# Two bank sets for the last expert units, two row buffers in turn, a full-shape down product and new orders in the slots

## The edit

- The expert units from slot 34 on (units 54 to 63) use banks 0 to 3 and banks 4 to 7 in turn, and the engines run them in orders of their own.
- The down product always has 128 rows of stationary and moving operand: the third block is padded from 64 to 128 columns with zeros, and the last product contracts 128 rows where it contracted 64. One copy of 384 columns takes the result out, where two copies did.
- Two row buffers are used in turn where there were eight, and only two are cleared; sends and stores wait until a buffer's former rows are read.
- In the slots with attention, the positions product of the routing stands behind the down product, the context product is in two halves around up 0 of the second unit, and VectorE, ScalarE and GpSimd have their steps in new places. One wait of the combination is for an output copy one sequence earlier. ScalarE makes an early Exp.

```diff
+    RP = UT * P
+    U_TAIL = 2 * (B + 2 - LAG)
+    XG = 2
...
-        gh = sb("gh", [P, 2, FK, GSL], bf16)
-        gl = sb("gl", [P, 2, 3, GSL], bf16)
+        gh = sb("gh", [P, 2, FK, RP], bf16)
+        gl = sb("gl", [P, 2, 3, RP], bf16)
...
-        b_even, b_odd, b_mid, b_last = bank[0], bank[1], bank[2], bank[3]
-        up_banks = ((b_even, b_odd), (b_mid, b_last), (b_even, b_odd), (b_mid,))
-        p_xd = b_even
-        p_eo = b_last
+        up_banks = [((bank[i], bank[i + 1]), (bank[i + 2], bank[i + 3]), (bank[i], bank[i + 1]), (bank[i + 2],))
+                    for i in (0, 4)]
+        p_xd = [bank[0], bank[4]]
+        p_eo = [bank[3], bank[7]]
...
+        def bank_set(u):
+            return 1 if u >= U_TAIL and u % 2 == 0 else 0
+        def unit_before(u):
+            if u < U_TAIL:
+                return u - 1
+            return u - 2 if u > U_TAIL else None
...
+                if e == 0 and g >= XG:
+                    for q in range(2):
+                        sp.wait_ge(fetched[q], (g - XG + 1) * GS // 2 * 64)
+                dst = eog[g % XG][e * GSL:(e + 1) * GSL, :]
...
-                if 1 <= s <= NG:
+                if 1 <= s <= XG:
                     clear_rows(s - 1)
...
+                    if b % GS == 0 and gr >= XG:
                         pool.wait_ge(sent[gr % 2], gr // 2 * GS * 4 * 16)
+                        for q in range(4):
+                            pool.wait_ge(xin_loaded[q], (gr - XG + 1) * E // 4 * 32)
                 for k in range(K_TOP):
                     g.indirect_dma_start(
-                        out=xg[gr], out_offset=bass.IndirectOffsetOnAxis(ap=idx[:, b, k, h:h + 1], axis=0),
+                        out=xg[gr % XG], out_offset=bass.IndirectOffsetOnAxis(ap=idx[:, b, k, h:h + 1], axis=0),
...
             for s in range(NSLOT):
                 u = 2 * (s - LAG)
+                tail = u >= U_TAIL
                 if seq(s - SCAT):
                     send(s - SCAT, 0)
+                if tail and seq(s - SCAT):
+                    send(s - SCAT, 1)
                 if seq(s + 1):
                     normalize_q(s + 1)
                 if unit(u):
-                    low_gates(u, 0, 2)
-                if seq(s - SCAT):
+                    low_gates(u, 0, 3)
+                if not tail and seq(s - SCAT):
                     send(s - SCAT, 1)
-                if unit(u):
-                    low_gates(u, 2, 3)
                 if seq(s - 1):
                     first_rstd(s - 1)
                 if 0 <= s < E:
                     split_weights(s)
                 if seq(s - GATH):
-                    fetch(s - GATH)
+                    fetch_ready(s - GATH)
+                    fetch_half(s - GATH, 0)
+                if tail and unit(u + 1):
+                    low_gates(u + 1, 0, 3)
+                if seq(s - GATH):
+                    fetch_half(s - GATH, 1)
                 if seq(s - COMB):
                     second_rstd(s - COMB)
-                if unit(u + 1):
+                if not tail and unit(u + 1):
                     low_gates(u + 1, 0, 3)
...
-                if b > 0:
-                    dve.wait_ge(va, b * 2)
+                if b > 1:
+                    dve.wait_ge(va, b * 2 - 2)
...
-            for s in range(NSLOT):
+            for s in range(B + 2):
...
                 if do_m:
                     gate_step(u, 2)
+                    gate_step(u, 3)
+                    low_part(u + 1)
+                    low_gate(u)
+                if do_y:
+                    state(s)
                 if do_z:
                     top(s - 2)
                     chosen(s - 2)
-                if do_y:
-                    state(s)
-                if do_m:
-                    gate_step(u, 3)
-                    low_part(u + 1)
-                    low_gate(u)
                 if do_w:
                     first_norm(s - 1)
+                if do_m:
+                    gate_step(u + 1, 0)
                 if do_z:
                     slot_rows(s - 2)
+                if do_m:
+                    gate_step(u + 1, 1)
                 if do_v:
                     combine(s - COMB)
                 if do_m:
-                    gate_step(u + 1, 0)
+                    gate_step(u + 1, 2)
                 if do_v:
                     second_norm(s - COMB)
                 if do_m:
-                    gate_step(u + 1, 1)
-                    gate_step(u + 1, 2)
                     gate_step(u + 1, 3)
                     low_gate(u + 1)
                 if unit(u + 2):
                     low_part(u + 2)
...
+            for s in range(B + 2, NSLOT):
+                u, b = 2 * (s - LAG), s - COMB
+                for i in range(2):
+                    if unit(u + i):
+                        gate_step(u + i, 0)
+                    if U_TAIL < u + i <= NU:
+                        low_gate(u + i - 1)
+                    if unit(u + i + 1):
+                        low_part(u + i + 1)
+                    if unit(u + i):
+                        gate_step(u + i, 1)
+                        gate_step(u + i, 2)
+                    if seq(b):
+                        if i:
+                            second_norm(b)
+                        else:
+                            combine(b)
+                    if unit(u + i):
+                        gate_step(u + i, 3)
...
-                a.activation(eo[:, u % 2, 0:2, :].rearrange("p t c -> p (t c)"), p_eo[:, 0:2 * C], ACT.Copy)
-                a.activation(eo[0:REST, u % 2, 2, :], p_eo[0:REST, 2 * C:3 * C], ACT.Copy).then_inc(eo_a, 1)
+                a.activation(eo[:, u % 2, :, :].rearrange("p t c -> p (t c)"), p_eo[bank_set(u)][:, 0:RP], ACT.Copy)\
+                    .then_inc(eo_a, 1)
...
+            act.wait_ge(const_ready, 5)
+            a.activation(warm[:, :], minus_one[:, :], ACT.Exp)
...
+                if do_m:
+                    silu_step(u, 0)
                 if unit(u - 1):
                     rows_out(u - 1)
                 if do_m:
-                    silu_step(u, 0)
+                    high_gate(u, 0)
                     silu_step(u, 1)
-                    high_gate(u, 0)
...
+            for s in range(B + 2, NSLOT):
+                u = 2 * (s - LAG)
+                for i in range(2):
+                    if unit(u + i):
+                        silu_step(u + i, 0)
+                    if U_TAIL < u + i <= NU:
+                        high_gate(u + i - 1, 3)
+                    if unit(u + i + 1):
+                        high_part(u + i + 1)
+                    if unit(u + i):
+                        high_gate(u + i, 0)
+                        silu_step(u + i, 1)
+                        silu_step(u + i, 2)
+                        high_gate(u + i, 1)
+                        high_gate(u + i, 2)
+                    if unit(u + i - 1):
+                        rows_out(u + i - 1)
+                    if unit(u + i):
+                        silu_step(u + i, 3)
+                    if i == 0 and seq(s - NORM):
+                        final_scale(s - NORM)
...
+                before = unit_before(u)
                 pe.wait_ge(xin_loaded[u % 4], (u // 4 + 1) * 32)
-                if u > 0:
-                    pe.wait_ge(silu_a, (u - 1) * FK + 3)
+                if before is None:
+                    pe.wait_ge(xa, n(B - 1, XA, "kz3"))
+                elif before >= 0:
+                    pe.wait_ge(silu_a, before * FK + 3)
...
                 if k == 0:
                     pe.wait_ge(low_v, u + 1)
                     if u < E:
                         pe.wait_ge(w_low, e + 1)
-                    if u > 0:
-                        pe.wait_ge(gate_v, (u - 1) * FK + 3)
+                    if before is None:
+                        pe.wait_ge(zv, n(B - 1, ZV, "prod"))
+                    elif before >= 0:
+                        pe.wait_ge(gate_v, before * FK + 3)
                 elif k == 1:
-                    if u > 0:
-                        pe.wait_ge(gate_v, (u - 1) * FK + 4)
-                        pe.wait_ge(eo_a, u)
+                    if before is None:
+                        pe.wait_ge(ya, B)
+                    elif before >= 0:
+                        pe.wait_ge(gate_v, before * FK + 4)
+                        pe.wait_ge(eo_a, before + 1)
                 else:
...
-                    pe.wait_ge(eo_a, u)
+                if u == 0:
+                    pe.wait_ge(pad_v, 2)
                 for q in range(UT):
-                    m = P if q < 2 else REST
-                    o_ = p_eo[0:m, q * C:(q + 1) * C]
-                    at = slice(q * P, q * P + m)
+                    o_ = p_eo[bank_set(u)][:, q * C:(q + 1) * C]
+                    at = slice(q * P, (q + 1) * P)
...
-                    ins = t.matmul(o_, gh[0:FT, u % 2, 3, at], wl[0:FT, e, w], start=False, stop=True)
+                    ins = t.matmul(o_, gh[:, u % 2, 3, at], wl[:, e, w], start=False, stop=True)
...
```

(107 more changed lines are left out.)

16 lines of the change are left out of this document (6 added, 10 removed).

## The program it belongs to

```python
q_prime = elu(q) + 1.0; k_prime = elu(k) + 1.0            # 16 heads of 8
context = einsum('bhtd,bhtde->bhte', q_prime, cumsum(einsum('bhtd,bhte->bhtde', k_prime, v), axis=2))
norm = einsum('bhtd,bhtd->bht', q_prime, cumsum(k_prime, axis=2))
x = layernorm(x + (context / (norm[..., None] + 1e-6)) @ w_out.T + b_out)
p = softmax(x @ gate_w.T); top 2; capacity = 80 places for each expert and sequence
h1 = einsum('ebcm,emh->ebch', dispatch, w1)               # 128 -> 448
h3 = einsum('ebcm,emh->ebch', dispatch, w3)
expert_out = einsum('ebch,ehm->ebcm', silu(h1) * h3, w2)  # 448 -> 128
x = layernorm(x + combine(expert_out, p))
```

## Where the time went without the edit

| Part of the profile before | value |
|---|---|
| median of the timed runs | 966.96 us |
| the profiled execution's own time, its span | 968.2 us, 966.5 us |
| TensorE matmul, VectorE, ScalarE, GpSimd busy | 770.7 (80%), 547.1 (57%), 538.8 (56%), 527.5 (55%) us |
| TensorE before its first unit transposes, waiting for the input's DMA | 9.2 us |
| HBM written | 41.94 MB |
| from the last down product's first output copy (928.99) to the end of the span | 37.5 us |
| last stretch, each `rows` fetch of GpSimd | 0.94 to 1.02 us, 0.30 between two |

### One profiled run, no edit

The page is one execution under the profiler, slowest core; times in us unless marked ns, Lnnn a source line. Parts: engine busy times, 40 slices in busy tenths (PEclk is TensorE's granted clock), DMA queues, the critical chain, the costliest instruction groups (busy, mean ns, idle before and its releaser), DMA issues. The chain is left out here.

```text
span 966.5 us, 35565 instructions
## 1 busy us (share of the span) xinstructions
PE 770.7 (80%) x14816; PEld 583.8 (60%) x14816; DVE 547.1 (57%) x1927; ACT 538.8 (56%) x1334; POOL 527.5 (55%) x651
## 2 busy tenths in 40 slices
PE   4877775999989989989998998998998866776730
PEld 3756564767767766767776776776776644444420
DVE  2445433646647766756767776676776664334432
ACT  2232323666656766757777777676776664335421
POOL 3244462634446665655666666656666666434455
PEclk7567667989979989989999999999999998789865
DMA  3166767511212222222222222222222212112111
GB/s 93 43 190 180 222 179 220 152 46 39 64 47 64 68 61 63 68 68 57 77 71 68 63 74 68 66 66 65 72 63 62 61 55 59 53 44 57 45 50 49
DMA packets 122067, 77.55 MB, mean 80 GB/s; under 512 B 13106, under 2 KB 117812, under 8 KB 121908
## 3 DMA queue, kind: packets, MB, share of 16 engines
q1 hardware_dynamic: 113716, 58.49, 21.2%
q0 software_dynamic: 8192, 16.79, 6.3%
HBM read 33.30 MB, written 41.94 MB: 78 GB/s over the span
## 5 line engine op out<-in xcount | busy, mean ns | idle before, releaser
L624 DVE TENSOR_TENSOR g<-sil,bank 128x320 f32<-128x320 f32 (+1 forms) x256 | 123.4, 482 | 237.2 <-ACT sil L782 236.4
L408 POOL TENSOR_TENSOR gl<-g,gh 128x320 bf16<-128x320 f32 x192 | 154.4, 817 | 89.3 <-ACT gh L789 88.2
L1021 PE MATMUL bank<-xdh,wh 128*128 128x320 bf16 x448 | 139.7, 312 | 42.5 <-DVE xdl L616 19.7
L782 ACT ACTIVATE sil<-bank 128x320 f32<-128x320 f32 (+1 forms) x256 | 110.7, 434 | 71.3 <-PE bank L1023 69.7
L435 POOL DMA_INDIRECT rows<-eog,idx x128 | 126.3, 987 | 44.3 <-issue 44.1
L789 ACT ACTIVATE gh<-g 128x320 bf16<-128x320 f32 (+1 forms) x256 | 119.1, 465 | 48.4 <-DVE g L624 44.0
L420 POOL DMA_INDIRECT xg<-x,idx x128 | 128.3, 1002 | 30.7 <-issue 28.1
L1023 PE MATMUL bank<-xdh,wl 128*128 128x320 bf16 x448 | 139.1, 310 | 0.0
L1022 PE MATMUL bank<-xdl,wh 128*128 128x320 bf16 x448 | 138.9, 310 | 0.0
L378 POOL TENSOR_TENSOR qn<-feat,rec 128x256 f32<-128x256 f32 x32 | 20.0, 626 | 203.1 <-DVE rec L508 203.1
L514 DVE TENSOR_TENSOR am<-bank,tri_q 128x512 f32<-128x512 f32 x128 | 87.6, 686 | 73.5 <-PE bank L970 72.8
(11 more groups left out here) (135 smaller groups left out, 1681.5 us busy)
## 6 DMA issues: line engine op xcount, KB each, us to landing
xg<-zrow SPq DMA_DIRECT2D x8, 1280.0 KB
eog<-zrow SPq DMA_DIRECT2D x8, 1024.0 KB
xin<-xg SPq DMA_DIRECT2D x64, 128.0 KB
eog<-eo SPq DMA_DIRECT2D x64, 128.0 KB, 1.8
wst<-w SPq DMA_DIRECT2D x24, 192.0 KB, 2.6
xT<-x_t SPq DMA_DIRECT2D x32, 128.0 KB, 2.7
x<-x SPq DMA_DIRECT2D x32, 128.0 KB, 2.5
out<-o SPq DMA_DIRECT2D x32, 128.0 KB, 1.9
```

What stands on the lines that cost most here:

```text
L408: g.tensor_tensor(gl[:, u % 2, k, :], g32[:, u % 2, k, :], gh[:, u % 2, k, :], ALU.subtract)\
L624: v.tensor_tensor(g32[part, u % 2, k, :], sil[part, k % 2, :], h3[part, 0:GSL], ALU.mult)\
L1021: t.matmul(o_, wh[:, e, w0:w0 + P], xdh[:, u % 2, :], start=True, stop=False)
```

## A guess before measuring

TensorE was taken to bound slots with attention and two units, and one bank set's serial chain the slots with units alone; 967 - 51 - 35 - 10 = 871 us, forecast as 877, range 848 to 915.

## On the chip

New time over old: 0.909, so faster.

The changed kernel takes 878.92 us (median of 4 runs, 875.15 to 879.74) where the kernel before takes 965.97 (958.88 to 972.57): a ratio of 0.909, with an interval of 0.902 to 0.916. That is 87 us less. The forecast was 877 us, in 848 to 915. Ratios are of fast executions alone; three of the seven of the kernel before that ran beside the first four experiments were slow ones, over 1.5% above its fastest.

A forecast was written before the change was run, and what follows sets the result against it.

The forecast's parts named there:

- The slots with attention: 27 slots with attention: 2.8 us saved less 0.9 taken back, 1.9 us each, 51 us in all.
- The drains: Down products: without the change of contraction from 128 to 64 rows, 1.1 us saved for a slot's two units.
- The wait of the positions product: Slots with attention: TensorE's 1.65 us wait per slot goes when the positions product stands behind the down product.
- 0.9 us of all gains given back: Slots with attention: new waits and the split context product take back 0.9 of 2.8 us per slot.
- The last stretch: Slots with units alone: two bank sets overlap units' chains, 10.59 to 7.1 us a unit, 35 us for ten.
- GpSimd would bound the pair: Slots with units alone: with two bank sets GpSimd's work limits two units to near 11 us, 5.5 a unit.
- The first slots: Start of the kernel: six buffer clears go, and the 9.2 us wait for the first unit's rows; 10 us saved.
- taken off for caution: Whole kernel: terms sum to 871 us, but each is taken near its full value, so 877 is forecast.
- The end, unchanged: Last 37 us of the kernel, GpSimd's fetches one by one: forecast to stay.

The follow-up runs named there:

- the first four experiments: Changed kernel with one edit each: old down-product shapes and two output copies (899.61 us), old orders (906.47), eight cleared row buffers (895.91), one bank set in last stretch (895.79).

## Review

### Why the total was right, and where its steps were not

**What made it faster.** No single part did. Each part taken out of the changed kernel by itself costs: the new orders 27.6 us (906.47), the full-shape down product with its single output copy 20.7 (899.61), two row buffers instead of eight 17.0 (895.91), two bank sets with their orders in the last stretch 16.9 (895.79). The sum is 82 of the 87 us. The parts were not added to the kernel before one by one, and shape and orders do not simply add (last section).

**The slots with attention: the size came near, half of its reason was false.** The forecast was 51 us, 1.9 us for each of 27 slots; the traces show 41.5, between the output copies of units 0 and 53. It counted two savings.

- *The drains, 1.1 us a slot: right, a little large.* Products of 64 contraction rows started 0.15 us behind their neighbour and the next one 0.15 to 0.16 behind them, where equal shapes are 0.06 apart. With the old shapes and the two output copies put back alone TensorE was busy 1.3 us longer in a slot, and the slot grew from 22.93 to 23.65 us, by 0.72. Seen at full clock this is nearly all of what a regular slot gained (23.78 to 22.93). The Trainium skill, TensorEngine Tiling (Array Packing), Key Properties, says that a change of tiling mode drains TensorE; the gaps at each change of contraction rows agree.
- *The wait of the positions product, 1.65 us a slot: this step failed.* The forecast held that putting it behind the down product takes the wait away, with 0.9 us of all gains given back. The wait went, and a new one of 1.47 us came: up 1 of the second unit waits for the copy of the result, which ScalarE reaches only when the first layernorm's scaling is through. With the old orders alone back, a slot at full clock took 22.79 to 22.93 us, as long as with the new ones. The saving of waits is nil; with the old shapes the new orders made a slot at full clock 0.13 us shorter (23.65 against 23.78).
- *What the orders did bring was not forecast: the granted clock stays up.* The kernel with the old orders took 906.47 us, because the clock fell to the 1.2 GHz level in 16 of 22 slots (8 to 29), each time at the end of a stop of TensorE of 1.44 us or up to 3 us behind it. In 12 of them it was down for about 3 us, which cost about 1 us each; in 4 it was down for about 7 us and TensorE also stopped in issue for 1.3 to 2.4 us, which cost 3.3 to 5.0 us each, more than half of the whole. With the new orders there is a stop as long (1.47 us) at another place, and the clock did not fall in any of these 22 slots. The length of the run of small products behind the stop does not explain this: with the context product whole again under the new orders the kernel took 876.90 us, no more than the changed kernel, with one fall; with it cut in halves under the old orders it took 896.66, with falls in 9 of 22 slots. So it is shown that the orders keep the clock up; by what is open. In 14 of the 16 slots the clock fell within 0.25 us of the stop's end, before the small products behind it could count. Ahead of the stop stand small state products and transposes with the old orders, the down product with the new ones: up to the stop's end TensorE was busy for 2.55 of 4.44 us against 3.00 of 4.47. But the same 2.55 us stand ahead of stops without a fall, and no run moved the positions product alone.
- *The long slots of before.* In the kernel before the same 22 slots took 44.7 us more than in the changed one (547.3 against 502.6), and 24 us of these are what its longer slots took over 23.78. Four of them, with stops in issue of 1.8 to 2.3 us and the clock down for 7 to 10 us, make up 19 of the 24. On the border to the last stretch about 4 us were lost again: the copy of unit 53 came 14.73 us behind the one of unit 52, where it had been 10.88. So 27 x 0.85 = 23 us from the regular slot and about 20 from the long ones, 43 in all, stand against the 41.5 measured.

**The last stretch: right mechanism, its bound mis-sized.** Two bank sets were to bring a unit from 10.59 us to 7.1, 35 us in all. The 10.59 us was one pair of copies; the ten units averaged 10.43, and they came to 7.98, a gain of 24.5 us. With one set alone and the common order the ten units took 102.56 us, near the 104.34 of before. The step that failed is the claim that GpSimd would bound the pair. A new wait did: with chains overlapped, TensorE wants the next unit's rows some 4 us before they come, since the sync engine issues their load behind two stores, of which one waits for the unit before and the other, the last to be ready, for ScalarE's final scaling. Four such waits of 3.9 to 4.4 us stand in the trace, each with a fallen clock behind it. With the loads ahead of the stores the stretch took 61.61 us and the kernel 855.34. That is 6.16 us for a unit, near the 5.5 us at which the forecast had put GpSimd's work. But that GpSimd bounds it there is not shown: it is busy for 47.02 of the 61.61 us, TensorE for 52.64, and the largest waits left are for VectorE.

**The first slots: mis-sized, 10 us against 24.1.** The forecast counted the 9.2 us wait for the first unit's rows, which fell to 2.5 us. The clears of the row buffers also slowed the attention slots ahead of it: with eight buffers cleared the slots 3 to 5 took 56.22 us, with two 42.11, at a DMA share of 0.64 against 0.32 and a clock of 0.65 against 0.83, and TensorE stood up to 4.37 us in issue. Six other kernels with two buffers took 42.6 to 48.3 us for these slots, so some us of the 24.1 vary from kernel to kernel. With eight buffers alone the first output copy came 21.6 us later and the kernel took 895.91.

So the last stretch fell 10.5 us short of its term and the attention slots 9.5, while the first slots gave 14.1 more than theirs. Together the terms were 5.4 us too large (96 against 90.6 in the traces, 0.5 of it at the end), and 6 us had been taken off for caution: the total came within 2 us because its errors cancelled.

**The end, unchanged, was right:** 37.0 us against 37.5.

### What to carry to other kernels

When a step is moved out of a wait, look on the same engine for the next wait in the loop, and ask what ends it: here it was as long as the old one. A wait that stays as long at another place can still cost less: with the old orders the clock fell at the stops of 1.44 us, with the new ones it did not at those of 1.47. So look at the granted clock around each stop, in narrow windows, and at what TensorE did ahead of it as well as behind it. When a second bank set overlaps two chains, everything that fed them is wanted earlier too; look for loads that stand in a queue behind stores that wait.

### What was not expected of the hardware

- Around a stop of 1.44 us the clock fell from 2.4 to 1.2 GHz in 16 of 22 slots, in 14 of them within 0.25 us of the stop's end, for about 3 us in 12 and about 7 us in 4; with the new orders it fell in none around a stop of 1.47 us, and once behind one of 1.89 us. At the lower level products of 128 columns in the last stretch started 0.11 us apart, against 0.056 at the full one. The Trainium skill, TensorE: Matmul & The Clock Gate, "Wait — 56ns, not 53.3ns?", gives 107 and 56 ns for these; the traces agree. How the chip judges activity was not tried.
- Shape and orders do not simply add. With old orders and old shape 6 of 22 slots had a fallen clock, with old orders and the full shape 16 of 22. Why the clock of the denser kernel fell more often is open.
- TensorE stopped in issue inside runs of small products or right behind them. While eight buffers were cleared, at a DMA share of 0.53 to 0.91 by slot, four such stops took 1.6 to 4.4 us. But with the old orders two stops of 2.4 us came with no clear under way and a DMA share of 0.01. So DMA traffic alone does not explain them; the profile names no releaser, and the cause is open.
